# Four reorderings around the routed layer of a four-layer fp32 kernel: halves of one-pass units, absolute sums, the first sorted weights, the last gates

## What was changed

- Halves: for the one-pass units (passes 15 and 16) the high and low halves of the next unit are made ahead of the pass's activations and their low halves; for two-pass units the order stays.
- Sums: the product of ones with the absolute sums, one per tile on TensorE, becomes one product for all 16 tiles after the last gate (`gate_sums`); the buffer of sums has room for all tiles, and the gate's other product waits for its mix alone.
- First sorted weights: ScalarE issues the load for pass 3, once the expert table is there; SyncE starts the first gather without waiting for that table.
- Last gates: the gates of tiles 11 to 15, the last mixes and the product of the top ranks are spread differently over chunks of passes 0 and 1 and of the last dense products of layer 1. Pass 0 uses other banks.

```diff
@@ -230,7 +230,7 @@
         sz = sb("sparsemax", [P, GT, 8, E1])
         sc = sb("sparsemax_scalars", [P, GT, 4])
-        absum = sb("abs_sums", [P, GT, 2, TB])
+        absum = sb("abs_sums", [P, TILES, 2, TB])
         coef = sb("coef", [P, TILES, E2])
@@ -305,7 +305,7 @@
         c2_sum, coef_done, order_done, table_done, order_new = (
             sem("cond_gate_sum"), sem("coef_done"), sem("order_done"), sem("table_done"), sem("order_new"))
-        coef_new = sem("coef_new")
+        coef_new, sums_mm = sem("coef_new"), sem("gate_sums_mm")
@@ -469,12 +469,17 @@
             if n == 0:
                 pe.wait_ge(const_in, 16 * CONST_IN)
-            pe.wait_ge(abs_done, n + 1)
+            pe.wait_ge(c2_sum, n + 1)
             for c in range(C):
-                pe.matmul(ps[6][:, LOGITS + 4 * n:LOGITS + 4 * n + E2], gate_cond(n)[:, c * P:(c + 1) * P], gate_raw[:, c, :],
-                          start=(c == 0), stop=(c == C - 1))
-            pe.matmul(ps[6][:, ABS + 2 * TB * n:ABS + 2 * TB * (n + 1)], ones[:, :],
-                      absum[:, n % GT, :, :].rearrange("p k b -> p (k b)"), start=True, stop=True).then_inc(gate_mm, 1)
+                mm = pe.matmul(ps[6][:, LOGITS + 4 * n:LOGITS + 4 * n + E2], gate_cond(n)[:, c * P:(c + 1) * P],
+                               gate_raw[:, c, :], start=(c == 0), stop=(c == C - 1))
+            mm.then_inc(gate_mm, 1)
+
+        def gate_sums(pe):
+
+            pe.wait_ge(abs_done, 2 * GROUPS)
+            pe.matmul(ps[6][:, ABS:ABS + 2 * TB * TILES], ones[:, :], absum[:, :, :, :].rearrange("p n k b -> p (n k b)"),
+                      start=True, stop=True).then_inc(sums_mm, 1)
@@ -494,7 +499,7 @@
         def pre_bank(p, k):
-            return ps[0 if (p, k) == (0, 1) else SIDE[k]]
+            return ps[SIDE[k] if p else (0, SIDE[0])[k]]
@@ -514,10 +519,11 @@
                     pe.wait_ge(w1_in[p % E2], 16 * (p // E2))
                 if fs[0] % 2 == 0:
-                    pe.wait_ge(act_f, 2 * p + k + 1)
-                if p == 0 and k == 0:
+                    pe.wait_ge(act_f, FIRST + 2 if (p, k) == (1, 0) else 2 * p + k + 1)
+                if p == 0 and k == 1:
                     pe.wait_ge(x_new, 4 * GROUPS - 1 + FIRST)
-                    order_of = products(0, (0,)) + products(0, (1,)) + products(1, (0, 1))
+                if p == 0 and fs[0] == 0:
+                    order_of = products(0, (0,)) + products(0, (1,)) + [n for f in fs[1:] for n in products(f, (0, 1))]
                 else:
@@ -628,6 +634,7 @@
                 elif p == 0:
                     act.wait_ge(gate_mm, GT * SORTED)
+                    act.wait_ge(abs_done, GT * SORTED)
                 act.wait_ge(act_f, n + FIRST)
@@ -673,6 +680,7 @@
             elif h:
                 dve.wait_ge(gate_mm, n - 1)
+                dve.wait_ge(abs_done, n - 1)
                 dve.wait_ge(c2_copy, n - 1)
@@ -682,11 +690,9 @@
             dve.wait_ge(c2_sum, n + 1)
-            if n >= GT:
-                dve.wait_ge(gate_mm, n - 1)
             v = gate_cond(n).rearrange(by_batch, b=TB, c=C)
             for k, (lo, hi) in enumerate(((0, VIS), (VIS, S))):
-                r = dve.tensor_reduce(absum[:, n % GT, k, :], v[:, :, :, lo:hi], AX.XY, ALU.add,
+                r = dve.tensor_reduce(absum[:, n, k, :], v[:, :, :, lo:hi], AX.XY, ALU.add,
                                       apply_absolute_value=True)
@@ -770,6 +776,7 @@
             dve.wait_ge(gate_mm, 2 * GROUPS)
+            dve.wait_ge(sums_mm, 1)
             sums = ps[6][:, ABS:ABS + 2 * TB * TILES].rearrange("p (n k b) -> p n k b", n=TILES, k=2)
@@ -983,12 +990,12 @@
                          w1[:, e, :, c, :].bitcast(F32)).then_inc(w1_out, 16)
-        def load_w1(sp, p):
-
-            e = sp.value_load(table[0:1, expert_at(p):expert_at(p) + 1], min_val=0, max_val=E2 - 1)
-            sp.wait_ge(pre_mm, 2 * (p - E2) + 2)
-            sp.dma_start(w1[:, p % E2].rearrange("p h c d -> p (h c d)").bitcast(F32),
-                         w1_d[bass.ds(e, 1)].rearrange("a p n -> (a p) n")).then_inc(w1_in[p % E2], 16)
+        def load_w1(eng, p):
+
+            e = eng.value_load(table[0:1, expert_at(p):expert_at(p) + 1], min_val=0, max_val=E2 - 1)
+            eng.wait_ge(pre_mm, 2 * (p - E2) + 2)
+            eng.dma_start(w1[:, p % E2].rearrange("p h c d -> p (h c d)").bitcast(F32),
+                          w1_d[bass.ds(e, 1)].rearrange("a p n -> (a p) n")).then_inc(w1_in[p % E2], 16)
@@ -1030,10 +1037,7 @@
             sp.wait_ge(order_new, 1)
             for q in range(1, UNITS + 1):
-                if q == 1:
-                    sp.wait_ge(table_done, 1)
-                    sp.wait_ge(w1_out, 16 * (GROUPS - 2))
-                if q < UNITS:
+                if 1 < q < UNITS:
                     load_w1(sp, first_pass(q))
@@ -1041,6 +1045,8 @@
                     sp.dma_start(x1_d[:, :, D:D + E2].rearrange("(t b) r e -> (b r) t e", b=TB), coef[:, :, :])\
                       .then_inc(coef_out, 16)
+                    sp.wait_ge(table_done, 1)
+                    sp.wait_ge(w1_out, 16 * (GROUPS - 2))
                     load_w1(sp, E2 + 1)
@@ -1470,17 +1476,18 @@
                     l1_main(pe, G, 1, EARLY)
                     if not n1:
-                        cond2(pe, n)
+                        gate(pe, n - 1)
                     l1_turn(pe, G, 0)
                     l1_main(pe, G, 1, MIDDLE)
                     if n >= 0:
-                        cond2(pe, n if n1 else n + 1)
+                        cond2(pe, n)
+                    if not n1:
+                        cond2(pe, n + 1)
                     l1_adapt(pe, G, 0)
...
                     l1_main(pe, G, 1, LATE)
                     if not n1:
-                        gate(pe, n - 1)
                         return
@@ -1497,18 +1504,22 @@
                 def route(pe):
                     last = Group(1, PAIRS, 1)
-                    expert_in(pe, 0, (0, 1))
+                    gate(pe, GT * DENSE)
+                    expert_in(pe, 0, (0,))
+                    gate(pe, GT * DENSE + 1)
+                    expert_in(pe, 0, (1,))
                     l1_turn(pe, last, 1)
                     expert_in(pe, 0, (2,))
                     l1_adapt(pe, last, 1)
-                    cond2(pe, GT * SORTED)
-                    gate(pe, GT * DENSE)
-                    cond2(pe, GT * SORTED + 1)
+                    for tt in range(GT):
+                        cond2(pe, GT * SORTED + tt)
+                    gate(pe, GT * SORTED)
                     expert_in(pe, 0, (3,))
-                    for n in range(GT * DENSE + 1, 2 * GROUPS):
-                        gate(pe, n)
-                    expert_in(pe, 1)
+                    gate(pe, GT * SORTED + 1)
+                    gate_sums(pe)
+                    expert_in(pe, 1, (0, 1, 2))
                     gate_top(pe)
+                    expert_in(pe, 1, (3,))
                     expert_out(pe, 0, None, (0,))
@@ -1607,11 +1618,17 @@
                     for k in (4, 5):
                         split_hi(act, *fixed_piece(k))
+                    act.wait_ge(table_done, 1)
+                    act.wait_ge(w1_out, 16 * (GROUPS - 2))
+                    load_w1(act, E2)
                     expert_act(act, 2, [(2, None)])
-                    act.wait_ge(table_done, 1)
                     for tt in range(GT):
                         unit_hi(act, 1, tt)
                     for p in range(E2, PASSES):
+                        q = unit_of(p)
+                        if SORTED <= q < UNITS:
+                            for tt in range(GT):
+                                unit_hi(act, q + 1, tt)
                         if p == PASSES - 1:
@@ -1619,9 +1636,9 @@
                                 copy_x(act, V0, tt, None)
                         expert_act(act, p, slots_of(p))
-                        if p == first_pass(unit_of(p)) and unit_of(p) < UNITS:
+                        if p == first_pass(q) and q < SORTED:
                             for tt in range(GT):
-                                unit_hi(act, unit_of(p) + 1, tt)
+                                unit_hi(act, q + 1, tt)
@@ -1658,8 +1675,6 @@
                         if n1:
                             cond_sum(dve, n1, tt)
-                        elif tt == 0:
-                            gate_cond_sum(dve, m)
                         else:
@@ -1668,11 +1683,12 @@
                         if n1 and m >= 1:
                             gate_abs(dve, m - 1)
+                        elif not n1 and tt == 0:
+                            for k in range(GT):
+                                gate_cond_sum(dve, m + k)
                         elif not n1:
-                            gate_abs(dve, m - 1 if tt == 0 else m)
+                            gate_abs(dve, m)
                         add_out(dve, G, tt)
-                        if not n1 and tt == 0:
-                            gate_cond_sum(dve, m + 1)
```

(7 more changed lines are left out.)

## The program it belongs to

```python
def _L2_ffn_ref(h, gate_w, gate_b, w1, b1, w2, b2):      # h: [64, 32, 512]
    vision_len = int(s * 0.3)
    text_strength = mean(abs(h[:, vision_len:, :]))
    vision_strength = mean(abs(h[:, :vision_len, :]))
    modality_ratio = text_strength / (vision_strength + 1e-08)
    gate_scores = softmax(concat([h, modality_ratio]) @ gate_w + gate_b)
    top_val, top_idx = top_k(gate_scores, 2)             # top_val normalised to sum 1
    pre = einsum('bsd,edf->ebsf', h, w1) + b1
    act = [tanh(pre[0]), gelu(pre[1]), silu(pre[2])]
    expert_out = einsum('ebsf,efd->ebsd', act, w2) + b2
    for i in range(2):                                   # experts chosen by the first row of a batch
        moe_out += top_val[..., i] * expert_out[top_idx[:, 0, i], batch]
# each layer L: x = x + ffn_L(cond_L(x, cond_128))
```

## The kernel as it stood

| | before |
|---|---|
| median of 3 runs | 535.39 us |
| profiled execution, its own time | 535.47 us |
| its span | 533.6 us |
| TensorE products busy | 499.1 us, 94% |
| VectorE / ScalarE / GpSimd busy | 262.5 / 209.1 / 219.2 us |
| one load of first weights, 2,048 KB, issue to landing | 7.9 us (median of 16) |
| one gather of a batch's rows, 64 KB | 3.4 us (median of 72) |

### Profiler output for the unedited kernel

How to read it: one execution, slowest core, us unless ns; L and a number is a source line. 1 busy time by engine, 2 the same in 40 slices (tenths; PEclk the granted TensorE clock), 3 DMA queues, 4 the chain that set the end, 5 groups by cost and what they waited for, 6 DMA issues and landing times.

```text
span 533.6 us, 10004 instructions
## 1 busy us (share of the span) xinstructions
PE 499.1 (94%) x3122; PEld 451.6 (85%) x3122; DVE 262.5 (49%) x653; ACT 209.1 (39%) x380; POOL 219.2 (41%) x165
## 2 busy tenths in 40 slices
PE   8979999999999999999699999999996959999992
PEld 7658898899999998998688899988995859888882
DVE  2875655577667776565113243436454132734331
ACT  2521213243233322262338646565457537433300
POOL 3344656644444333231234342434523131676670
PEclk9887999999999999979799999999998879999997
DMA  7976573315666562155868888676450750022323
GB/s 285 244 257 218 160 249 115 108 49 170 217 217 204 199 216 65 41 181 194 205 227 300 264 259 323 219 248 235 154 200 1 273 187 20 14 57 72 81 67 105
DMA packets 55475, 92.06 MB, mean 173 GB/s; under 512 B 17432, under 2 KB 38552, under 8 KB 53352
## 3 DMA queue, kind: packets, MB, share of 16 engines
q1 hardware_dynamic: 54256, 88.02, 52.0%
q10 hardware_dynamic: 1168, 3.42, 1.9%
HBM read 72.74 MB, written 18.95 MB: 172 GB/s over the span
## 4 chain that ended last, share of the span: by engine, by line
PE 84%; issue 4%; DVE 3%; ACT 2%; DMA 2%; POOL 1%; SPq 1%; ACTq 1%; DVEq 0%
PE bank L526 20%; PE bank L544 16%; PE bank L408 16%; PE bank L420 11%; PE bank L377 5%; PE bank L370 5%; PE bank L474 3%; PE bank L464 3%; PE bank L435 2%; DMA windows<-in_windows 2%; ACT act_f L620 2%; PE bank L1231 1%; POOL cond_lo L905 1%; DVE mix_kernels_split L1168 1%; DMA cond_f<-c_scratch 1%
## 5 line engine op out<-in xcount | busy, mean ns | idle before, releaser
L526 PE MATMUL bank<-cond_hi,w_rows 128*128 128x256 f32 x608 | 117.8, 295 | 1.7 <-issue 1.7
L1793 POOL TENSOR_TENSOR act_lo<-act_f,act_hi 128x512 fp32r<-128x512 f32 x38 | 51.3, 1350 | 148.9 <-ACT act_hi L632 148.9
L526 PE MATMUL bank<-cond_lo,w_rows 128*128 128x256 f32 x304 | 90.1, 298 | 16.1 <-issue 11.6
L526 PEld LDWEIGHTS bank<-cond_hi,w_rows 128*128 128x128 f32 x608 | 100.7, 203 | 2.4 <-issue 1.7
L888 POOL TENSOR_TENSOR cond_lo<-cond_f,cond_hi 128x512 fp32r<-128x512 f32 x48 | 71.5, 1491 | 69.4 <-ACT cond_hi L552 65.8
L544 PE MATMUL bank<-w_rows,act_hi 128*128 (+1 forms) x304 | 95.8, 396 | 0.0
L900 POOL TENSOR_TENSOR x_rows<-x_rows,ffn_bias 128x512 f32<-128x512 f32 (+1 forms) x48 | 65.1, 1357 | 62.3 <-DVE act_f L756 55.2
L620 ACT ACTIVATE act_f<-bank,small 128x256 f32 (+1 forms) x148 | 60.6, 472 | 76.4 <-PE bank L526 75.3
L726 DVE SCALAR_TENSOR_TENSOR x_rows<-bank,coef_pass,x_rows 128x512 f32<-128x512 f32 (+1 forms) x32 | 24.0, 751 | 110.6 <-PE bank L544 108.0
L526 PEld LDWEIGHTS bank<-cond_lo,w_rows 128*128 128x128 f32 x304 | 61.3, 203 | 18.2 <-issue 17.2
L552 ACT ACTIVATE cond_hi<-cond_f 128x512 fp32r<-128x512 f32 x48 | 30.1, 627 | 92.1 <-DVE cond_f L660 48.8
(11 more groups left out here) (188 smaller groups left out, 674.5 us busy)
## 6 DMA issues: line engine op xcount, KB each, us to landing
w_rows<-w_scratch SPq DMA_DIRECT2D x16, 2048.0 KB, 7.9
windows<-in_windows SPq DMA_DIRECT2D x12, 512.0 KB, 6.0
stage<-in_w SPq DMA_DIRECT2D x12, 512.0 KB, 4.5
w_scratch<-w_rows SPq DMA_DIRECT2D x6, 1024.0 KB, 5.4
cond_f<-c_scratch SPq DMA_DIRECT2D x72, 64.0 KB, 3.4
x_rows<-in_x SPq DMA_DIRECT2D x8, 512.0 KB, 7.2
x_rows<-x_scratch SPq DMA_DIRECT2D x56, 64.4 KB, 2.0
x_scratch<-x_rows SPq DMA_DIRECT2D x7, 512.0 KB, 6.1
```

Of the source, the lines that this page charges most:

```text
L526: mm = pe.matmul(pre_bank(p, k)[:, (f % 2) * GR:(f % 2 + 1) * GR], (w1h, w1l)[a][:, p % E2, c, f * P:(f + 1) * P], (ch, cl)[w][q % 2][:, c ...
L1793: pool.tensor_tensor(al[p % 2][:, 2 * k:2 * k + 2, :], af[:, 2 * k:2 * k + 2, :], ah[p % 2][:, 2 * k:2 * k + 2, :].bitcast(F32), ALU.subtr ...
```

## Measured

Change in run time: -5.3%.

The changed kernel takes 505.61 us (median of 4 runs, 503.51 to 509.12) against 535.17 us of the kernel before, measured with it (median of 4, 531.17 to 536.42). The ratio is 0.9465, with a 95% interval of 0.9397 to 0.9533. The profiled execution took 503.51 us, its span is 501.7 us.

What follows compares the result with a forecast made beforehand. TensorE, busy for 94% of the span, was taken to bound the kernel. Terms of 15.7 + 3.5 + 3 + 1.5 = 23.7 us were to bring 535.4 to about 512 us, range 504 to 520.

Steps and rivals of the forecast that it cites:

- the order of the halves around the two one-pass units: Passes 15 and 16: making the halves first closes both gaps, 11.6 us, and returns 1.7 and 2.4 us of low clock: 15.7 us.
- The condition that the prediction named: One-pass units: the gathered data are there by then, since the earlier unit's low half frees the buffer for the gather sooner.
- the second term: Before the first sorted pass: earlier gather and weight load issue return half of 7.1 us of waiting and slow products, 3.5 us.
- The term of the sums: TensorE's busy path: fifteen of sixteen products of absolute sums go, 0.23 us a pair, about 3 us.
- The term of the gates between dense chunks: Gates between dense chunks may hold the clock, offset by two adjacent gate mixes' waits for VectorE: 1.5 us.
- The low clock that the prediction had seen at 227 us: The clock sags at 227 us; gates between dense chunks may hold it, part of the 1.5 us term.

## Afterwards

### Why the prediction held, and which of its terms did not

The measured gain is 29.6 us by the medians (535.17 to 505.61 us) and 31.9 us by the two profiles (533.6 to 501.7 us of span), where 23.7 us were forecast.

The main cause of the gain is the order of the halves around the two one-pass units (passes 15 and 16). The prediction had argued that ScalarE's three activation functions held back the next unit's high half, that TensorE idled 11.6 us for it and lost 4.1 us more to the low clock behind, 15.7 us together. With the halves' order alone changed, on ScalarE and GpSimd, the kernel before took 519.9 us against 536.4 us on the same chip, and its trace has 14.7 us less exactly there; in the full change the stretch from the start of pass 15 to that of pass 17 went from 36.2 to 22.8 us and the 48 products of pass 17 from 8.13 to 5.63 us. The condition that the prediction named, that the gathered rows land early enough, holds in the full change: ScalarE made the high halves for pass 16 from 384.9 us on, 9 us before that pass began. With the halves' order alone changed it held only in part: ScalarE stood waiting for the gather before its activations, and TensorE then waited 0.90 us in pass 16.

What the low clock costs is seen at the pauses. Behind each of those of 4.36, 4.95, 5.75 and 5.86 us the granted clock was 0.50 (1.2 GHz). Behind the 4.95 us pause it stayed there for 5.5 us and was 1.00 (2.4 GHz) from then on, and 48 products took 8.39 us instead of 5.64 us. Behind the pauses of 1.84 us (ahead of the top ranks' product in the changed kernel) and 1.89 us (ahead of pass 3 with the first load cut down) it stayed at 1.00.

The step that failed is the second term, 3.5 us ahead of the first sorted pass (pass 3), where half of 7.1 us of pause and low clock was to come back because the gather is issued earlier. It gave nothing: the pause went from 4.36 to 4.95 us. The prediction took the second weight load to be the limit, and counted the earlier issue of the gather as half won. With the old issue put back into the changed kernel, pass 3 started 17.2 us after the order was written, with the new one 17.7 us; with the second load and the share store held until the gather had landed, 17.1 us. Only when the first load was cut from 2,048 to 256 KB did it fall, to 14.6 us, and a gather then landed in 2.5 us and not 7.3 us. So the first load is the limit: the gather competes with it, and in either order of issue the last high half of the gathered rows began 15.0 to 15.6 us after the order was written. The Trainium skill, DMA: Bandwidth & Descriptors, Rules for kernel authors, says that spreading transfers over several issuing engines gives no bandwidth, since they run on the same 16 engines and interleave; the runs agree, with 17.2 and 17.7 us.

The term of the sums, about 3 us for fifteen products of 0.23 us on TensorE's busy path, was right in size: with one product a tile put back into the changed kernel, the stretch from the start of layer 1 to the write of the order took 3.0 us more. The term of the gates between dense chunks, 1.5 us, was too small. That stretch gained 7.1 us, of which the sums are 3.0, so placing and waits gave 4.1 us. Of that, 1.3 us are an idle stretch of TensorE at the start of pass 0, 1.66 us in the kernel before and 0.35 us after: VectorE mixed tile 13 only at 212.3 us, behind two additions and a wait for the preceding product of sums, and after the change it mixes tiles 12 and 13 one behind the other, at 199.7 and 200.6 us. The low clock that the prediction had seen at 227 us is gone as well. In the kernel before it fell to 0.50 at about 226.5 us with TensorE busy, behind 2.8 us of the gate's products of 3 and 8 columns, and the 48 products of pass 1 took 8.43 us, while VectorE stood 2.83 us waiting for the product of the top ranks behind them. After the change those gates stand between dense chunks and the clock is 1.00 throughout. But it is worth little, since VectorE's chain of small operations then sets the order's time and TensorE waits 1.84 us for it: from the end of the last product of sums to the write of the order it went from 13.5 to 12.9 us. The remaining 2.2 us weren't taken apart.

Two things were left out of the sum. With the wider buffer of sums, which shifts what lies behind it, 48 products of a pass take 5.64 us instead of 5.76 us, in the kernel before with only that buffer widened as well; 12 such passes are the 1.4 us between pass 3 and pass 15 (with only the buffer widened 0.4 us of them showed there, and no gain in the whole time). And layer 0, which the change doesn't touch, took 95.2 us in the profile before and 88.7 us in the one after, a scatter that runs from 88.6 to 97.9 us over eight profiles. Without layer 0 the traces differ by 25.4 us, close to the 23.7 us, but in part by luck: the 3.5 us that failed to come are made good by gates worth 2.6 us more than their term, 1.4 us of the wider buffer and 1.4 us behind the last product that nothing explains. Why the medians differ by 4.2 us more than that stays open. Scatter of layer 0 can do it, but the same excess stands in other runs: 16.5 us by the medians against 13.2 us by the traces without layer 0 with the halves' order alone changed, 31.7 against 25.8 us with the old issue put back.

### What to carry to other kernels

Where an engine makes the next stage's operands and also finishes this stage's results, look which of the two the bottleneck needs first: moving ScalarE's two copies, 1.13 us together, ahead of 9 us of its activations, and GpSimd's two subtractions with them, closed two pauses of 5.8 us and took back what the low clock behind them had cost. Issuing a transfer earlier, or from another engine, was worth nothing here, where a larger transfer needed at the same time competes with it (17.7 against 17.2 us); fewer bytes ahead of it were (14.6 us). Compare traces from landmark to landmark, so that scatter in an untouched stage isn't counted for the change.

### What the runs showed of the hardware

Widening a buffer by 448 bytes per partition, which shifts the weights behind it, with no other edit, changed the pace of 48 products of 256 columns from 120 to 117.5 ns each; that the address is the cause is argued, and the mechanism wasn't looked for. The granted clock fell to 0.50 behind TensorE's pauses of 4.36 to 5.86 us and stayed at 1.00 behind those of 1.84 and 1.89 us; it also fell with no pause, at the end of 2.8 us of products of 3 and 8 columns one behind the other. Layer 0, the same instructions in eight kernels, took 88.6 to 97.9 us, with a mean granted clock of 0.98 to 0.91, but not in step with it (95.2 us at 0.91, 97.9 us at 0.93). A switch of ScalarE between activation functions cost 1.41 us, from the end of one activation at 402.11 us to the start of the next at 403.52 us, with the table load of 1.28 us in it; the Trainium skill, ScalarE: Activation LUTs, What ACT_TABLE_LOAD costs, gives 1,283 ns for the load, which agrees, and about 2.66 us for the whole switch with a drain, which these rows don't show.
